# Cross attention with a mixture of experts: value work and projections moved earlier, fillers redistributed, fewer masks in the first group

## The chip, the cores and the metric

One Trainium2 chip, all 8 of its cores. Each core runs the same program on one batch element of its own, and the cores do not talk to each other. The time is device microseconds of the slowest core, so a single late core sets it.

## The reference

Each batch element has x (256 rows of 128) and a context (512 rows of 128). Cut to what matters:

```
xn = layernorm(x)
q, k, v = xn @ Wq.T, ctx @ Wk.T, ctx @ Wv.T            # 16 heads of 8 channels
attn = softmax(q k.T * 128**-0.5, axis=queries)        # over the 256 queries, for each key
attn = attn / sum over keys of attn
x = x + (attn v) @ Wo.T
top1 = argmax(layernorm(x) @ Wg.T)                     # 8 experts, one for each row
x = x + expert_top1(layernorm(layernorm(x)))           # 128 -> 32, gelu, -> 128
```

The softmax runs over the queries, so with keys on partitions and queries along the free axis its maximum and its sum are taken along a row, for each key and head.

## The kernel before

A *unit* is one head with one block of 128 keys against all 256 queries: a 128x256 score tile. There are 16 heads times 4 key blocks, 64 units. Two units fill one PSUM *bank* (128x512), so there are 32 banks, numbered m = 0 to 31. Heads are taken in four *groups* (i = 0 to 3) of four heads, 8 banks each; a group has two halves of two key blocks. In the second half of group 3 the units are ordered by head, elsewhere by head and then key block.

The queues are written out by hand, each engine working strictly in the order of its program:

- **TensorE** makes the scores of bank m into one of four PSUM buffers (`scores(m)`, L687 to L718), which it may do when ScalarE is done with bank m - 4. Behind certain banks hang *jobs*, in `jobs[m]`: the projections of q for group 1 (`project_q1`), of q for the other groups (`project_q`), of V (`project_v`, two halves), the products of the weighed values with the exponentials (`values(i, half, b)`, L725), and the preparation of the first expert layer (`first_layer`, `merge_wo`). *Fillers* (`keep_busy`) are products of constants whose result nobody reads.
- **VectorE** takes the row maximum of each bank (L508), and behind certain banks copies a projection out of PSUM (`make_q1`, `make_q`, `copy_v`, `copy_w1`) or takes reciprocals of the sums (`reciprocal_sums`).
- **ScalarE** takes the exponential of each unit and sums its row (L606). The sum of the units of the last half goes to PSUM for the first piece of `PIECES` and to SBUF for the others.
- **GpSimd** multiplies q by a mask for each head (a *mask block*, `q_block`), so that a product over all 128 rows gives the scores of one head; splits q and k in a high and a low part (`split_q`); and multiplies V by the reciprocal sums of a half group (`weigh(h)`, h = 0 to 6, in order). In group 0, two banks read 32 rows directly (`m < STRIPS`), without a mask.
- **SyncE** issues the transfers which move k and q of groups 1 to 3 to the partitions where they are needed; GpSimd's `spread_moved(i)` waits for those of q and makes the four mask blocks of group i.

The order on GpSimd matters for this change. It is, in the kernel before: two mask blocks of group 0, high part of k, two mask blocks of group 0, low part of k, q of group 1, four mask blocks of group 1, `split_q`, `weigh(0)`, `weigh(1)`, `w1_scaled`, and then

```
            spread_moved(2)
            weigh(2)
            w1_bias
            weigh(3)
            spread_moved(3)
```

and on TensorE `values(i, half, 0)` waits for `v_hat_ready` to reach `i * HALVES + half + 1`, which is the count of `weigh` steps done.

After bank 31 comes the tail: the last half's sums and values in pieces, the output projection, the second norm, the routing, and the expert layers (gelu, mask product `hid_m` on VectorE, second layer on TensorE).

## Time and profile before

| | |
|---|---|
| median of the runs | 52.74 us (52.64 to 52.84, 2 runs) |
| the profiled execution | 51.8 us |
| span of its slowest core (core 2) | 50.0 us |
| spans of the 8 cores | 48.8 to 50.0 us |
| busy on core 2: PE, DVE, ACT, POOL | 41.2, 33.5, 37.0, 20.1 us |

The span runs from the first to the last instruction of a core; the profiled execution's time has 1.8 us around it. It was 0.9 us shorter than the median of the runs. PE is TensorE, DVE VectorE, ACT ScalarE, POOL GpSimd. A product of float32 operands stands in the profile as two instructions.

### The profile page before, as it was taken

Reading aid. Unit: us, or ns where it says so; the run is one execution under the profiler, and the core shown is the slowest. Engines: PE = TensorE matmul, PEld = TensorE weight load, DVE = VectorE, ACT = ScalarE, POOL = GpSimd, SP = SyncE. Lnnn points to the kernel's source line nnn. Section 1 sums busy time; section 2 is a strip of 40 time slices with the busy share of each in tenths; the row PEclk is TensorE's granted clock in tenths of the full one; section 3 lists DMA queues with packets and bytes.
Section 4 is the critical chain, followed back from the end, with each engine's and each line's share of the span. In section 5 each row is a group of like instructions: output and inputs, shape, how many; then the busy total and the mean of one; then the engine's idle time right before and its main releaser. Section 6 shows DMA issues by size and latency. Waiting matters only on the chain.

```text
span 50.0 us, 1124 instructions; the slowest of 8 cores (48.8 to 50.0 us)
## 1 busy us (share of the span) xinstructions
PE 41.2 (82%) x339; PEld 28.0 (56%) x339; DVE 33.5 (67%) x95; ACT 37.0 (74%) x149; POOL 20.1 (40%) x50
## 2 busy tenths in 40 slices
PE   3999998959809679929999999999899989977800
PEld 4977885737509454314468465554657459764700
DVE  1044079999965999925664998997998371947320
ACT  0916339599999989998998699999999913509010
POOL 4865602999899790069607720120200000320000
PEclk9999999999999999999999999999999999999999
DMA  0592164004144322243210000000000000000012
GB/s 0 123 250 49 55 157 175 0 0 105 26 102 107 87 53 64 54 105 79 53 33 0 7 0 0 13 0 0 0 0 0 0 0 0 13 0 0 0 32 73
DMA packets 2134, 2.27 MB, mean 45 GB/s; under 512 B 456, under 2 KB 1616, under 8 KB 2128
## 3 DMA queue, kind: packets, MB, share of 16 engines
q1 hardware_dynamic: 1840, 2.06, 17.7%
q10 hardware_dynamic: 288, 0.13, 0.9%
q8 instruction: 3, 0.05, 0.4%
q14 instruction: 3, 0.02, 0.2%
HBM read 1.01 MB, written 0.13 MB: 23 GB/s over the span
## 4 chain that ended last, share of the span: by engine, by line
PE 36%; ACT 21%; issue 18%; DVE 13%; DMA 5%; POOLq 2%; POOL 1%; DVEq 0%
ACT expd L606 19%; PE scores L715 12%; PE o_acc L723 10%; DVE neg_max L508 5%; DMA x_sb<-x 5%; PE scores L638 2%; POOLq L77 2%; PE mixed_too L658 1%; PE mixed_too L849 1%; PE mixed L826 1%; PE scores L648 1%; DVE v_ones L443 1%; PE scores L633 1%; ACT hid L621 1%; DVE q_rows L422 1%
## 5 line engine op out<-in xcount | busy, mean ns | idle before, releaser
L606 ACT ACTIVATE expd<-scores,neg_max 128x256 f32<-128x256 f32 x63 | 27.4, 574 | 1.6 <-DVE neg_max L502 0.6
L508 DVE TENSOR_REDUCE neg_max<-scores 128x2 f32<-128x512 f32 x31 | 20.2, 677 | 4.1 <-PE scores L715 3.9
L606 ACT ACTIVATION_READ_ACCUMULATOR expd<-scores,neg_max 128x1 f32 x63 | 17.3, 280 | 0.0
L715 PE MATMUL scores<-q_block,k_rows 128*128 128x256 f32 x60 | 13.7, 321 | 3.0 <-ACT expd L606 2.8
L715 PEld LDWEIGHTS scores<-q_block,k_rows 128*128 128x128 f32 x60 | 8.9, 189 | 8.4 <-issue 8.2
L723 PE MATMUL o_acc<-expd,v_hat 128*32 128x256 f32 x128 | 10.1, 389 | 0.2 <-POOL v_hat L351 0.2
L314 POOL TENSOR_SCALAR q_block<-q_rows,key_pack 128x256 fp32r<-128x256 f32 x12 | 5.5, 478 | 4.5 <-DMA q_rows<-q_parts 4.4
L633 PE MATMUL scores<-const-bfloat16-1.0 128*128 128x128 bf16 x48 | 5.6, 263 | 1.8 <-ACT expd L606 1.1
L633 PEld LDWEIGHTS scores<-const-bfloat16-1.0 128*128 128x128 bf16 x48 | 4.2, 121 | 3.1 <-issue 2.6
L351 POOL TENSOR_TENSOR v_hat<-v_ones,recip_sum 128x72 f32<-128x72 f32 x7 | 2.1, 310 | 7.2 <-DVE recip_sum L449 6.8
L723 PEld LDWEIGHTS o_acc<-expd,v_hat 128*32 128x32 f32 x128 | 3.0, 108 | 2.9 <-POOL v_hat L351 0.5
L389 POOL TENSOR_TENSOR rstd<-var,minus_half 128x2 f32<-128x2 f32 x1 | 0.7, 705 | 7.4 <-DVE var L542 7.4
L333 POOL TENSOR_SCALAR q_block<-q_rows,key_pack 128x256 fp32r<-128x256 f32 x4 | 1.9, 478 | 2.6 <-DVE q_rows L422 2.6
L572 ACT ACT_TABLE_LOAD x1 | 1.3, 1283 | 1.2 <-PEq L897 1.2
L398 DVE BATCH_NORM_STATS2 stats<-x_sb 128x6 f32<-128x128 f32 x2 | 0.5, 285 | 2.2 <-DMA x_sb<-x 2.2
L411 DVE SCALAR_TENSOR_TENSOR k_rows<-k_hi,key_pack,scores 128x256 fp32r<-128x256 f32 x1 | 0.5, 481 | 1.7 <-ACT k_hi L576 1.7
L615 ACT ACTIVATE hid_raw<-scores 128x256 f32<-128x256 f32 x2 | 0.8, 383 | 1.1 <-PE scores L820 1.1
L344 POOL TENSOR_TENSOR k_parts<-k_all,k_parts 128x256 fp32r<-128x256 f32 x2 | 1.4, 736 | 0.0
L579 ACT ACTIVATE x_t<-scores 128x256 f32<-128x256 f32 x1 | 0.4, 383 | 1.3 <-PE scores L648 1.3
L617 ACT ACTIVATE onehot_t<-scores 8x256 f32<-8x256 f32 x1 | 0.4, 372 | 1.3 <-PE scores L831 1.3
L609 ACT ACT_TABLE_LOAD x1 | 1.3, 1283 | 0.0
L638 PE MATMUL scores<-key_pack,wk_rows 128*128 128x256 f32 x2 | 1.2, 715 | 0.0
(151 smaller groups left out, 64.2 us busy)
## 6 DMA issues: line engine op xcount, KB each, us to landing
k_rows<-k_parts SPq DMA_DIRECT2D x12, 64.0 KB, 2.0
ffn_pack<-ffn_in SPq DMA_DIRECT2D x1, 401.0 KB, 3.2
q_rows<-q_parts SPq DMA_DIRECT2D x8, 32.0 KB, 1.9
key_pack<-key_in SPq DMA_DIRECT2D x1, 197.5 KB, 2.7
x_sb<-x SPq DMA_DIRECT2D x1, 128.0 KB, 2.4
key_pack<-key_in SPq DMA_DIRECT2D x1, 128.0 KB, 4.0
wq_t<-query_in ACTq DMA_DIRECT2D x1, 64.0 KB, 2.7
wv_t<-value_in SPq DMA_DIRECT2D x1, 64.0 KB, 3.7
```

What stands on the lines that cost most here:

```text
L314: pool.tensor_scalar(q_block[:, i - 1, j, :], q_rows[:, i - 1, :].bitcast(F32), of_head[:, j:j + 1], 1.0, ALU.mult, ALU.mult).then_inc(s[f ...
L333: pool.tensor_scalar(q0_block[:, j, :], q0_rows[:, :].bitcast(F32), of_head0[:, j:j + 1], 1.0, ALU.mult, ALU.mult).then_inc(s["q_block_rea ...
L344: pool.tensor_tensor(k_parts[:, 1, KEY_HALVES[n]], k_all[:, KEY_HALVES[n]], k_parts[:, 0, KEY_HALVES[n]].bitcast(F32), ALU.subtract).then_ ...
L351: pool.tensor_tensor(v_hat[:, half_units(i, half), slot(i)].rearrange("p (j b) c -> p j b c", b=PAIR), v_ones[:, half * PAIR:(half + 1) * ...
L508: dve.tensor_reduce(neg_max[:, m * PAIR:(m + 1) * PAIR], S[m % RING][:, :].rearrange("p (b n) -> p b n", b=PAIR), AX.X, ALU.max, negate=Tr ...
L572: act.activation(warm[:, :], zero[:, :], ACT.Exp)
L606: act.activation(expd[:, u, :], scores_of(u), ACT.Exp, bias=neg_max[:, u:u + 1], scale=1.0, accum_out=sum_of(u)).then_inc(s["exps_done"], 1)
L609: act.activation(warm[:, :], zero[:, :], ACT.Gelu)
L633: pe.matmul(bank[:, 0:P], busy, busy, start=True, stop=True)
L638: pe.matmul((S[2], G)[n][:, 0:L // 2], wk_rows[:, :], ctx_t[:, KEY_HALVES[n]], start=True, stop=True).then_inc(s["k0_projected"], 1)
L715: ins = pe.matmul(scores_of(m * PAIR + b), k, q, start=True, stop=True)
L723: return pe.matmul(O[j * ROWS:(j + 1) * ROWS, 0:N], v_hat[:, u, :], expd[:, u, :], start=(l == 0 and i in (0, PACKED)), stop=(l == LB - 1 ...
```

## The change

- **Start.** 28 fillers instead of 21 before x is needed; the two fillers ahead of the first product of k are gone.
- **Fillers between banks.** The twelve of `FILL` are gone.
- **V.** Its two halves are projected after banks 3 and 5 (before: 6 and 8) and copied by VectorE after bank 6 (before: 9).
- **q of groups 2 and 3.** Projected after bank 7 and taken over by VectorE after bank 8 (before: 5 and 6).
- **Masks of group 0.** Heads 0 and 1 are read as 32 rows in both halves (banks 0, 1, 4, 5), so GpSimd makes two mask blocks instead of four.
- **Masks of group 1.** Two blocks, `weigh(0)`, the other two blocks, `split_q`, `weigh(1)`. Before: four blocks, `split_q`, `weigh(0)`, `weigh(1)`.
- **Value products** move to banks 9, 10; 12, 13; 15, 16; 19, 21; 24, 25; 28, 28. GpSimd's order from `w1_scaled` on is unchanged.
- **First layer** becomes two jobs: `first_layer` after bank 18, `first_bias` after bank 20; VectorE's copy after bank 21.
- **Pieces** of the last half: 4, 2, 1, 1 units instead of 2, 2, 2, 1, 1.
- **Tail.** The first mask product of the hidden layer is made in two halves of 128 columns, and the second layer starts on the first of them.

```diff
--- before.py
+++ after.py
@@ -33,7 +33,7 @@
 PARTS = 2
 HB = E * H // P
 EB = E // HB
-PIECES = (2, 2, 2, 1, 1)
+PIECES = (4, 2, 1, 1)
 SHARED = GROUPS * HALVES - 1
 STRIPS = 2
 PACKED = GROUPS - 1
@@ -42,19 +42,19 @@
 KEY_HALVES = (slice(0, L // 2), slice(L // 2, L))
 
 
-WARMUPS = 21
-BUSY = {"keys": 2, "normalise": 3, "copy_o_t": 5, "rstd": 8}
-
-FILL = {4: 2, 5: 2, 10: 2, 12: 2, 19: 2, 24: 2}
+WARMUPS = 28
+BUSY = {"normalise": 3, "copy_o_t": 5, "rstd": 8}
+
 PROJECT_Q1 = 2
-PROJECT_Q = 5
-PROJECT_V = (6, 8)
-COPY_V = 9
-FIRST_LAYER = 19
-COPY_W1 = 20
+PROJECT_V = (3, 5)
+COPY_V = 6
+PROJECT_Q = 7
+FIRST_LAYER = 18
+FIRST_BIAS = 20
+COPY_W1 = 21
 MERGE_WO = 23
 COPY_MERGED = 24
-VALUES = {(0, 0): (13, 14), (0, 1): (15, 16), (1, 0): (17, 18), (1, 1): (21, 22), (2, 0): (25, 26), (2, 1): (28, 28)}
+VALUES = {(0, 0): (9, 10), (0, 1): (12, 13), (1, 0): (15, 16), (1, 1): (19, 21), (2, 0): (24, 25), (2, 1): (28, 28)}
 COPY_O = 28
 TURN_O = 29
 NORMALISE = 31
@@ -144,7 +144,7 @@
         k_all = sb("k_all", [P, L])
         k_parts = sb("k_parts", [P, PARTS, L], F32R)
         q_rows = sb("q_rows", [P, GROUPS - 1, N], F32R)
-        q0_block = sb("q0_block", [P, TILES, N], F32R)
+        q0_block = sb("q0_block", [P, TILES - STRIPS, N], F32R)
         q_block = sb("q_block", [P, GROUPS - 1, TILES, N], F32R)
         v_ones = sb("v_ones", [P, LB, HEADS, C + 1])
         neg_max = sb("neg_max", [P, UNITS])
@@ -309,8 +309,8 @@
             pool.tensor_tensor(q_scale[:, :], scaled_var[:, :], minus_half[:, :], ALU.pow).then_inc(s["q_scale_ready"], 1)
             pool.memset(v_hat[:, UNITS // 2:, :], 0.0).then_inc(s["v_hat_zeroed"], 1)
 
-            def spread_heads(i):
-                for j in range(TILES):
+            def spread_heads(i, heads=range(TILES)):
+                for j in heads:
                     pool.tensor_scalar(q_block[:, i - 1, j, :], q_rows[:, i - 1, :].bitcast(F32), of_head[:, j:j + 1], 1.0,
                                        ALU.mult, ALU.mult).then_inc(s[f"q_block_ready_{i}"], 1)
 
@@ -328,17 +328,13 @@
 
             pool.wait_ge(s["keys_loaded"], 16)
             pool.wait_ge(s["q0_ready"], 1)
-            def spread_first(heads):
-                for j in heads:
-                    pool.tensor_scalar(q0_block[:, j, :], q0_rows[:, :].bitcast(F32), of_head0[:, j:j + 1], 1.0,
-                                       ALU.mult, ALU.mult).then_inc(s["q_block_ready_0"], 1)
-
-            spread_first(range(STRIPS, TILES))
+            for j in range(STRIPS, TILES):
+                pool.tensor_scalar(q0_block[:, j - STRIPS, :], q0_rows[:, :].bitcast(F32), of_head0[:, j:j + 1], 1.0,
+                                   ALU.mult, ALU.mult).then_inc(s["q_block_ready_0"], 1)
             pool.wait_ge(s["k_half_made"], 1)
             pool.tensor_copy(k_parts[:, 0, KEY_HALVES[0]], k_all[:, KEY_HALVES[0]]).then_inc(s["k_hi_ready"], 1)
             pool.wait_ge(s["k_made"], 1)
             pool.tensor_copy(k_parts[:, 0, KEY_HALVES[1]], k_all[:, KEY_HALVES[1]]).then_inc(s["k_hi_ready"], 1)
-            spread_first(range(STRIPS))
             for n in range(HALVES):
                 pool.wait_ge(s["k_hi_ready"], n + 1)
                 pool.tensor_tensor(k_parts[:, 1, KEY_HALVES[n]], k_all[:, KEY_HALVES[n]],
@@ -363,12 +359,13 @@
             pool.wait_ge(s["q1_rest_ready"], 1)
             pool.tensor_tensor(q_rows[:, 0, :], q1_rest[:, :], q1[:, :], ALU.add).then_inc(s["q1_ready"], 1)
             pool.wait_ge(s["q1_ready"], 1)
-            spread_heads(1)
-            split_q()
+            spread_heads(1, range(0, PAIR))
             pool.wait_ge(s["v_copied"], 1)
             pool.wait_ge(s["ones_filled"], 1)
             pool.wait_ge(s["v_hat_zeroed"], 2)
             weigh(0)
+            spread_heads(1, range(PAIR, TILES))
+            split_q()
             weigh(1)
             pool.wait_ge(s["ffn_loaded"], 16)
             pool.tensor_tensor(w1_scaled[:, :, :], w1, ln_scale.unsqueeze(2).to_broadcast([P, E, H]),
@@ -560,8 +557,9 @@
             dve.wait_ge(s["masks_spread"], 1)
             for a in range(HB):
                 dve.wait_ge(s["gelu_done"], a + 1)
-                dve.tensor_tensor(hid_m[:, a, :], hid[:, a, :], S[2][:, a * N:(a + 1) * N], ALU.mult).then_inc(
-                    s["hid_masked"], 1)
+                for cols in ((slice(0, P), slice(P, N)) if a == 0 else (slice(0, N),)):
+                    dve.tensor_tensor(hid_m[:, a, cols], hid[:, a, cols], S[2][:, a * N + cols.start:a * N + cols.stop],
+                                      ALU.mult).then_inc(s["hid_masked"], 1)
             dve.wait_ge(s["y_projected"], NB)
             dve.tensor_copy(y_sb[:, 1, :], x2_bank(1)[:, 0:D]).then_inc(s["y1_ready"], 1)
 
@@ -650,7 +648,6 @@
             pe.wait_ge(s["queries_loaded"], 16)
             pe.wait_ge(s["centre_ready"], 1)
             pe.matmul(S[1][:, 0:P], centre[:, :], wq_t[:, :], start=True, stop=True).then_inc(s["wq_centred"], 1)
-            keep_busy(S[3], BUSY["keys"])
             pe.wait_ge(s["wk_rows_ready"], 1)
             project_k0(0)
             pe.wait_ge(s["q_scale_ready"], 1)
@@ -694,7 +691,7 @@
                     pe.wait_ge(s[f"k_lo_moved_{i}"], 16 * PARTS)
                 if i == 0:
                     pe.wait_ge(s["q0_ready"], 1)
-                    need(pe, s["q_block_ready_0"], m + 1 - STRIPS if m < TILES + STRIPS else TILES)
+                    need(pe, s["q_block_ready_0"], m % TILES + 1 - STRIPS)
                 else:
                     pe.wait_ge(s[f"q_block_ready_{i}"], of_unit(m * PAIR + PAIR - 1)[1] + 1)
                 need(pe, s["exps_done"], PAIR * (m + 1 - RING))
@@ -702,14 +699,13 @@
                     pe.wait_ge(s["wq_c_ready"], 1)
                 if m == RING - 1:
                     pe.wait_ge(s["k_half_made"], 1)
-                keep_busy(S[m % RING], FILL.get(m, 0))
                 for b in range(PAIR):
                     i, j, l = of_unit(m * PAIR + b)
                     keys, rows = slice(l * P, (l + 1) * P), slice(j * ROWS, (j + 1) * ROWS)
-                    if m < STRIPS:
+                    if i == 0 and j < STRIPS:
                         k, q = k_rows[rows, 0, keys], q0_rows[rows, :]
                     elif i == 0:
-                        k, q = k_rows[:, 0, keys], q0_block[:, j, :]
+                        k, q = k_rows[:, 0, keys], q0_block[:, j - STRIPS, :]
                     else:
                         k, q = k_rows[:, i, keys], q_block[:, i - 1, j, :]
                     ins = pe.matmul(scores_of(m * PAIR + b), k, q, start=True, stop=True)
@@ -737,11 +733,14 @@
                     ins.then_inc(s["pv_done"], 1)
 
             def first_layer():
-                pe.wait_ge(s["w1_made"], 2)
+                pe.wait_ge(s["w1_made"], 1)
                 pe.wait_ge(s["q_made"], 1)
                 pe.matmul(G[:, 0:E * H], centre[:, :], w1_scaled[:, :, :].rearrange("p e h -> p (e h)"),
                           start=True, stop=True)
                 pe.matmul(G[:, E * H:E * H + E], centre[:, :], wg_t, start=True, stop=True)
+
+            def first_bias():
+                pe.wait_ge(s["w1_made"], 2)
                 for a in range(HB):
                     ins = pe.matmul(G[:, E * H + E + a:E * H + E + a + 1],
                                     w1_bias[:, a * EB:(a + 1) * EB, :].rearrange("p e h -> p (e h)"), ones[:, :],
@@ -769,6 +768,7 @@
                 after(PROJECT_V[half], project_v, half)
             after(PROJECT_Q, project_q)
             after(FIRST_LAYER, first_layer)
+            after(FIRST_BIAS, first_bias)
             after(MERGE_WO, merge_wo)
             for (i, half), banks in VALUES.items():
                 for b, m in enumerate(banks):
@@ -844,8 +844,8 @@
                 pe.matmul(x2_bank(t)[:, 0:D], onehot_t[:, t * P:(t + 1) * P], b2_sb[:, :], start=False, stop=False,
                           skip_group_check=True)
             for a in range(HB):
-                pe.wait_ge(s["hid_masked"], a + 1)
                 for t in range(NB):
+                    pe.wait_ge(s["hid_masked"], (t if a == 0 else NB) + 1)
                     ins = pe.matmul(x2_bank(t)[:, 0:D], hid_m[:, a, t * P:(t + 1) * P], w2[:, a, :], start=False,
                                     stop=(a == HB - 1), skip_group_check=True)
                     if a == HB - 1:
```

## Rows read from the trace of the kernel before

**Rows 1.** All cores: span in us and mean granted TensorE clock.

```profile
core 0: 49.9 us, clock 0.995
...
core 2: 50.0 us, clock 1.000
...
core 4: 49.6 us, clock 0.927
```

**Rows 2.** Timeline of ScalarE, core 2: start, length, instruction, idle before.

```profile
9.67 0.16 ACT L606 ACTIVATION_READ_ACCUMULATOR expd<-scores,neg_max 128x1 f32 x1
...
19.02 0.18 ACT L606 ACTIVATION_READ_ACCUMULATOR expd<-scores,neg_max 128x1 f32 x1
...
23.09 0.36 ACT L606 ACTIVATION_READ_ACCUMULATOR expd<-scores,neg_max 128x1 f32 x1
23.61 0.47 ACT L606 ACTIVATE expd<-scores,neg_max 128x256 f32<-128x256 f32 x1 [0.16 <-DVE neg_max L508]
...
28.07 0.47 ACT L606 ACTIVATE expd<-scores,neg_max 128x256 f32<-128x256 f32 x1 [0.38 <-DVE neg_max L508]
...
38.19 0.52 ACT L606 ACTIVATION_READ_ACCUMULATOR expd<-scores,neg_max 128x1 f32 x1
```

**Rows 3.** Timeline of TensorE, core 2, scores of banks 8 and 16.

```profile
15.06 0.47 PE L715 MATMUL scores<-q_block,k_rows 128*128 128x256 f32 x2 [1.55 <-ACT expd L606]
...
22.38 0.47 PE L715 MATMUL scores<-q_block,k_rows 128*128 128x256 f32 x2 [0.99 <-ACT expd L606]
```

**Rows 4.** Chain of waits, core 2, one step of value products.

```profile
22.85 0.57 PE o_acc L723 x8
```

**Rows 5.** Timeline of GpSimd, core 2, masks and weighing.

```profile
10.09 0.93 POOL L333 TENSOR_SCALAR q_block<-q_rows,key_pack 128x256 fp32r<-128x256 f32 x2
...
14.23 1.84 POOL L314 TENSOR_SCALAR q_block<-q_rows,key_pack 128x256 fp32r<-128x256 f32 x4
...
21.64 1.84 POOL L314 TENSOR_SCALAR q_block<-q_rows,key_pack 128x256 fp32r<-128x256 f32 x4 [2.88 <-DMA q_rows<-q_parts]
23.45 0.31 POOL L351 TENSOR_TENSOR v_hat<-v_ones,recip_sum 128x72 f32<-128x72 f32 x1
```

**Rows 6.** Timeline of GpSimd, core 1, masks of group 2.

```profile
20.74 1.84 POOL L314 TENSOR_SCALAR q_block<-q_rows,key_pack 128x256 fp32r<-128x256 f32 x4 [1.46 <-DMA q_rows<-q_parts]
```

**Rows 7.** Timeline of SyncE's queue, core 2, moves of q for group 2.

```profile
16.44 2.41 SPq L265 DMA_DIRECT2D q_rows<-q_parts  x4
```

**Rows 8.** Timeline of VectorE, core 2, bank 6, q, V.

```profile
13.04 0.64 DVE L508 TENSOR_REDUCE neg_max<-scores 128x2 f32<-128x512 f32 x1
13.60 0.41 DVE L433 TENSOR_TENSOR q_all<-scale,general 128x256 f32<-128x256 f32 x1
...
16.86 0.68 DVE L443 COPY v_ones<-o_acc 128x512 f32<-128x512 f32 x1
```

**Rows 9.** Timeline of TensorE, core 2, start.

```profile
0.76 2.40 PE L633 MATMUL scores<-const-bfloat16-1.0 128*128 128x128 bf16 x21 [0.76 <-PEq L897]
3.21 0.69 PE L648 MATMUL scores<-ident_logits,x_sb 128*128 128x128 f32 x2
...
4.57 1.22 PE L638 MATMUL scores<-key_pack,wk_rows 128*128 128x256 f32 x2
```

**Rows 10.** Timeline of TensorE, core 0, start.

```profile
3.65 0.69 PE L648 MATMUL scores<-ident_logits,x_sb 128*128 128x128 f32 x2 [0.49 <-DMA x_sb<-x]
...
6.87 1.06 PE L663 MATMUL mixed<-x_t,wq_rows 128*128 128x256 f32 x2
```

**Rows 11.** Timeline of TensorE, core 4, start.

```profile
3.49 0.69 PE L648 MATMUL scores<-ident_logits,x_sb 128*128 128x128 f32 x2 [0.32 <-DMA x_sb<-x]
...
4.85 0.70 PE L638 MATMUL scores<-key_pack,wk_rows 128*128 128x256 f32 x2
```

**Rows 12.** Stretches of core 4: busy (x) PE, PEld, DVE, ACT, POOL; clock; DMA.

```profile
15.10:18.40 3.30, 3.30 (x18) 2.95 (x16) 2.85 (x6) 2.81 (x13) 2.38 (x7) 0.50 0.32 76
```

**Rows 13.** Timeline of VectorE, core 2, mask products.

```profile
45.94 0.75 DVE L563 TENSOR_TENSOR hid_m<-hid,scores 128x256 f32<-128x256 f32 x2 [0.37 <-ACT hid L621]
```


## The prediction

> **What bounds the kernel now.** I read the spans of the cores first, then ScalarE's timeline on the slowest core, then TensorE, GpSimd and SyncE around each place where ScalarE had nothing to do. Cores 0, 2 and 4 end within 0.4 us of each other although their stories differ [rows 1], so all eight must be kept in view.
>
> On core 2 the 64 exponentials are the spine. The first ends at 9.83 us (9.67 + 0.16), the last at 38.71: 63 steps in 28.88 us [rows 2]. While work is there, units end 0.425 us apart: ten steps from 19.20 to 23.45 [rows 2]. A bank is 0.85 us. 63 x 0.425 is 26.8, so 2.1 us are lost. Reading the ends across each gap gives 0.35 us at banks 8 and 10, 0.8 at banks 16 to 19 (the first of these gaps is the start at 23.61), 0.65 at banks 20 and 21 (start at 28.07), and 0.3 in the startup and in the six units whose sums go to SBUF, which end 0.455 apart instead of 0.425 (inside the last six steps) [rows 2].
>
> Causes. Bank 8's scores start at 15.06 [rows 3], after the first mask block of group 1, which GpSimd begins at 14.23 and ends 0.48 later [rows 5]. Bank 16's scores start at 22.38 [rows 3], after the first block of group 2, begun at 21.64 when a q transfer landed [rows 5]. After that TensorE is late for all: scores with 0.57 us of value products behind them cost 1.0 us a bank [rows 4], more than ScalarE's 0.85, and the first layer adds 1.0 us before bank 20. From bank 21 to the end ScalarE is never short. The tail is a chain of small steps.
>
> **The change, part by part, on core 2.**
>
> *Start.* 21 fillers take 2.40 us [rows 9], about 0.105 each: the array runs at 1.2 GHz. 28 end 0.74 us later, so the transposes of x can begin at about 3.75, not 3.21 (core 2), 3.49 (core 4) or 3.65 (core 0) [rows 9, 10, 11]: 0.1 to 0.5 us later. Everything up to the first exponential hangs on them, through x_t and wk_rows on ScalarE. Against this stands the clock. Core 4's first k product takes 0.70 us, core 2's 1.22 [rows 9, 11], and core 0 still projects q at half speed, 1.06 us from 6.87 [rows 10]. Core 0 also had the longest idle ahead of x, 0.49 us. Filling it may raise the clock there before k instead of after q, worth some 1.2 us on that core: 0.5 on k as between cores 2 and 4, and as much again on the scale and q products behind it. Core 2 had no such idle; it loses 0.5 by the delay and, by my estimate, regains 0.2, since its clock rises at the same moment and less then runs slow: +0.3, bounds -0.7 and +0.5. The two fillers removed ahead of k cost nothing in themselves: k waits for wk_rows.
>
> By the Trainium skill (TensorE: Matmul & The Clock Gate, Part 4: PE-mode transpose), transposes don't count as work for the clock, and with the two fillers gone they are nearly all that stands between start and k. By the rows alone core 4 rose in spite of 0.32 us idle and transposes, so I give it only a rival.
>
> *Group 0.* Bank 4 no longer waits for a mask, but needs the same exponentials and has V ahead of it, so it comes when it did. GpSimd's second pair of blocks (10.09, 0.93 with overlap, 0.89 spacing [rows 5]) goes; the low part of k, its transfer and group 1's masks come 0.89 us earlier. Bank 8 then starts at about 14.2. VectorE: bank 6 at 13.04, V's copy behind it 0.6, banks 7 and 8, then q's take-over, in place of q at 13.60 and V at 16.86 [rows 8]. Every maximum is ahead of ScalarE. **The 0.35 us goes.**
>
> `values(0,0)` after bank 9: V is copied by 14.2, `weigh(0)` follows two mask blocks and is done at 14.6, before TensorE asks at 15.0. No wait.
>
> *q of group 2.* VectorE takes q over at 15.4 to 15.8, GpSimd splits it from 15.85: SyncE starts the four q transfers at about 16.25, against 16.44 [rows 7]. So what GpSimd gains on group 1 does not reach group 2: 0.2 us earlier.
>
> *The new wait.* `values(1,0)` now stands after bank 15, and needs `weigh(2)`. GpSimd makes `weigh(2)` only behind all four mask blocks of group 2: 1.81 us from the first block to it, and 0.31 for itself [rows 5]. Queued behind the waiting product on TensorE is bank 16, whose own mask would be ready after the first block. Core 1 waits 1.46 us for the same transfers where core 2 waits 2.88 [rows 5, 6]; six of the eight cores are like core 1. With such a landing: blocks from 21.64 - 1.4 - 0.2 = 20.05, `weigh(2)` done 22.17, products 22.2 to 22.8, bank 16 at 22.8. From there the rows of before apply: scores at 22.38, exponential at 23.61, 1.23 later [rows 2, 3]. ScalarE gets bank 16 at 24.0, but without any loss would have ended bank 15 at 9.83 + 31 x 0.425 + 0.1 = 23.1. Loss with the refill of its pipeline: 1.0 us, +0.1 for bank 17. With core 2's own landing (20.05 + 1.4) it is 2.5. Bounds: 0 if the backlog covers it, 2.5.
>
> *After bank 16.* Products on 19 and 21 and a split first layer leave six banks at some 4.6 us of TensorE against 5.1 of ScalarE. The old 0.8 and 0.65 us go, if the clock is full. Bias and merge wait for nothing late. The removed fillers here were 0.1 to 0.2 us each on TensorE and are inside those 0.65.
>
> *Pieces.* Two of six units sum to PSUM: 2 x 0.03 = -0.06. *Tail.* The two mask products take 0.75 us [rows 13]; the second layer can start 0.14 us earlier, but its last operand comes 0.1 later: -0.1, bounds 0 and -0.2.
>
> **Sum.** Core 2 with its own slow landing: +0.3 - 0.35 - 0.8 - 0.65 + 2.5 - 0.16 = +0.84. With a landing as on core 1: +0.3 - 1.8 + 1.1 - 0.16 = -0.56. A core whose landing was early before never lost the 0.8, so it has at most 0.35 + 0.65 = 1.0 to gain against 1.1, and with start and tail ends at about +0.2, less the 1.2 of the clock on core 0. Two of eight landings were slow in the execution shown, and the slowest core counts, so I take the first: 50.0 + 0.8, or 51.8 + 0.8 = 52.6 for that execution. The median lay 0.9 above it: **53.4 us**.
>
> **Rivals.**
>
> *Both even out* (the likeliest sum without a slow landing on a late core). The q landing varies from run to run. With core 1's landing everywhere, cores 0 and 2, which end last, gain 0.5 and more and the others lose 0.2; the slowest is then some 0.5 earlier: 52.2. For it: six of eight cores.
>
> *The new wait is hidden.* If `weigh(2)` comes before ScalarE's backlog ends, only gains stay: -1.1 (banks 8 to 21 on a typical core, tail included) to -1.7: 51.3. For it: the backlog at bank 15 is 2.5 us. Against: the sum above passes it by 1.0.
>
> *The clock falls at the new wait* (slower). TensorE has nothing from the end of bank 15 (20.7) to 22.2. On core 4 the granted clock is 0.50, 1.2 GHz, from 15.1 to 18.4 us [rows 12], and before it stood the idle ahead of bank 8, which was of this length (1.55 us on core 2 [rows 3]). At half speed a bank with products takes nearly 2 us against ScalarE's 0.85, just when no backlog is left. Of a stretch like core 4's 3.3 us half is lost, 1.7, less 0.5 of slack: 1.2 on top of 53.4, 54.6. It decides if the fall comes before bank 21. For it: the fillers between banks are gone and the idle is longer. Against: cores 0 and 2 kept their clock through the same gap [rows 1].
>
> *The clock rises later at the start.* With the fillers ahead of k gone a core projects k and q at half speed as core 0 did, and adds the 0.5 of delay: 0.8 on top: 54.2.
>
> **Chances.** Forecast (53.4) 0.35, evened out (52.2) 0.20, hidden (51.3) 0.15, clock falls (54.6) 0.22, clock rises late (54.2) 0.08. Range 51.7 to 54.7, from the hidden case to the clock's fall. About 2% is what a measurement of this kernel can tell from none: 51.7 and 53.8. Faster: 0.12 of the hidden and 0.03 of the evened case, 0.15. Slower: 0.24 of the two clock cases and 0.07 of the forecast, 0.31. Within: 0.54.
>
> **What would show it.** Transposes of x near 3.75 on all cores. Bank 8 near 14.2 less the shift of the start, with no gap of ScalarE at units 16 and 20. TensorE idle for 1.5 to 2 us behind bank 15, ended by `weigh(2)` (v_hat, L351) and not by a mask block; ScalarE's single large gap at unit 32, about 1 us, 2 or more on a core with a late landing; none at unit 40. I am wrong if that gap is absent, if TensorE's clock is 0.5 behind it, or if the clock now rises early on every core so that the start gains over 0.5 us.

## The result and the profile after

The changed kernel takes 56.0 us (median of 12 runs, 55.45 to 56.66), the kernel before on the same chip 52.78 (10 runs, 52.09 to 53.29): ratio 1.065, 95% interval 1.058 to 1.071. It is **slower**, by 1.3 us more than the top of the range. The profiled execution took 55.87 us. In this and all further ratios, runs in which one half of the cores was disturbed are left out, so a median of all runs can lie above its ratio, and where too few were left no ratio is given.

Spans and granted clocks of three of the eight cores, as in [rows 1]:

```profile
core 0: 51.9 us, clock 0.963
...
core 3: 54.1 us, clock 0.937
core 4: 53.8 us, clock 0.967
```

I read core 3, the slowest. The page's row of the granted clock, in 40 slices of 1.35 us, and two of its groups (busy time and mean, then the idle time before them and what ended it):

```profile
PEclk9999999999999999975555799999999999999999
...
L604 ACT ACTIVATE expd<-scores,neg_max 128x256 f32<-128x256 f32 x63 | 27.2, 648 | 5.4 <-DVE neg_max L505 4.8
...
L719 PE MATMUL o_acc<-expd,v_hat 128*32 128x256 f32 x128 | 11.2, 428 | 3.8 <-POOL v_hat L347 3.8
```

Value products waited 3.8 us for `v_hat`, 3.6 of them at one place, and the clock fell right there. TensorE's timeline of core 3: start, length, tiles, idle before.

```profile
3.70 0.64 PE L646 MATMUL scores<-ident_logits,x_sb 128*128 128x128 f32 x2
...
14.53 1.06 PE L711 MATMUL scores<-q_block,k_rows 128*128 128x256 f32 x4 [0.21 <-DMA k_rows<-k_parts]
...
19.64 1.06 PE L711 MATMUL scores<-q_block,k_rows 128*128 128x256 f32 x4
24.31 1.08 PE L719 MATMUL o_acc<-expd,v_hat 128*32 128x256 f32 x8 [3.61 <-POOL v_hat L347]
25.32 0.80 PE L711 MATMUL scores<-q_block,k_rows 128*128 128x256 f32 x2
26.05 1.08 PE L719 MATMUL o_acc<-expd,v_hat 128*32 128x256 f32 x8
...
28.08 1.05 PE L738 MATMUL general<-w_scaled,centre 128*128 128x256 f32 x2
```

Bank 8 starts at 14.53 and waits 0.21 where it waited 1.55 [rows 3]. Banks 14 and 15 are done at 20.7. Then nothing runs until `values(1,0)` starts at 24.31, with bank 16 queued behind it until 25.32. Eight value products now take 1.08 us; at the full clock they took 0.64.

GpSimd on the same core, as in [rows 5]; then SyncE's queue with its q transfers, as in [rows 7]:

```profile
14.74 0.31 POOL L347 TENSOR_TENSOR v_hat<-v_ones,recip_sum 128x72 f32<-128x72 f32 x1
...
22.15 1.84 POOL L314 TENSOR_SCALAR q_block<-q_rows,key_pack 128x256 fp32r<-128x256 f32 x4 [3.84 <-DMA q_rows<-q_parts]
23.95 0.31 POOL L347 TENSOR_TENSOR v_hat<-v_ones,recip_sum 128x72 f32<-128x72 f32 x1
```

```profile
16.67 2.37 SPq L265 DMA_DIRECT2D q_rows<-q_parts  x4
```

`weigh(2)` (23.95) stands behind four mask blocks, and these behind a q transfer that lands 5.48 us after its first issue (22.15 - 16.67). In the kernel before, six cores had 3.8 us and two (2 and 3) 5.2 and 4.85. Here all eight have 4.9 to 5.6.

ScalarE on core 3, as in [rows 2], and the granted clock by stretch (columns as in [rows 12]), for cores 3 and 0:

```profile
22.42 1.00 ACT L604 ACTIVATE expd<-scores,neg_max 128x256 f32<-128x256 f32 x1
...
26.88 0.47 ACT L604 ACTIVATE expd<-scores,neg_max 128x256 f32<-128x256 f32 x1 [3.40 <-DVE neg_max L505]
...
28.62 0.47 ACT L604 ACTIVATE expd<-scores,neg_max 128x256 f32<-128x256 f32 x1 [0.78 <-DVE neg_max L505]
```

```profile
20.80:24.10 3.30, 0.00 (x0) 0.00 (x0) 0.67 (x2) 2.68 (x14) 1.95 (x5) 0.93 0.30 71
24.10:27.50 3.40, 3.19 (x20) 1.35 (x21) 0.69 (x1) 0.62 (x3) 0.73 (x2) 0.50 0.11 29
```

```profile
24.10:27.50 3.40, 3.40 (x18) 2.42 (x18) 2.05 (x4) 1.83 (x9) 0.71 (x2) 0.51 0.05 12
```

From unit 31 (22.42) to unit 32 (26.88) is 4.46 us where a unit takes 0.41. What such a step takes over 0.41 is called the **gap** at the unit below; here it is 4.05. On core 3 the clock is down to 0.50 (1.2 GHz) as the products begin. On core 0 the first products still run at full speed and the stretch at 0.51 follows them. All eight cores show such a stretch, begun between 22.1 and 26.3 us: 3.4 us long on five, 6.8 on cores 3, 5 and 7.

I compare kernels below by the **exponential stretch**, the time from the start of the first exponential to the start of the last on a core. It is free of the start and of the tail. Before: 27.4 to 28.5 us. After: 30.2 to 32.0.

The tail, core 3: GpSimd and the rest are as before, and the second layer starts on the first half of the mask product. VectorE's mask products and the second layer's first products:

```profile
49.71 0.81 DVE L561 TENSOR_TENSOR hid_m<-hid,scores 128x128 f32<-128x128 f32 x3 [0.38 <-ACT hid L619]
```

```profile
50.06 0.49 PE L849 MATMUL mixed_too<-ffn_pack,hid_m 128*128 128x128 f32 x2
```

They follow in 0.35 us, where core 2 before needed 0.47, from the 45.94 of [rows 13] to this row:

```profile
46.41 0.49 PE L849 MATMUL mixed_too<-ffn_pack,hid_m 128*128 128x128 f32 x2 [0.26 <-DVE hid_m L563]
```

### The profile page after: what moved, and what is told of

Same layout as the page of the kernel before. It is cut to its first block, busy times and chain, and to the rows that moved or that the text cites. A ratio compares the mean times of both kernels' runs of the same rounds, so it can differ in the third digit from the quotient of the medians.

```text
span 54.1 us, 1105 instructions; the slowest of 8 cores (51.6 to 54.1 us)
## 1 busy us (share of the span) xinstructions
PE 44.0 (81%) x332; PEld 29.6 (55%) x332; DVE 33.4 (62%) x94; ACT 36.6 (68%) x149; POOL 19.2 (36%) x48
## 4 chain that ended last, share of the span: by engine, by line
PE 30%; DVE 20%; issue 16%; ACT 11%; DMA 7%; POOL 5%; SPq 3%; POOLq 1%; DVEq 0%
DVE neg_max L505 11%; ACT expd L604 8%; PE o_acc L719 7%; PE scores L711 7%; DMA q_rows<-q_parts 7%; PE scores L631 6%; POOL q_block L314 3%; SPq L265 3%; PE scores L636 2%; PE general L738 2%; PE mixed_too L849 1%; POOLq L77 1%; PE mixed L826 1%; PE mixed_too L655 1%; DVE v_ones L440 1%
## 5 line engine op out<-in xcount | busy, mean ns | idle before, releaser
L604 ACT ACTIVATION_READ_ACCUMULATOR expd<-scores,neg_max 128x1 f32 x63 | 19.9, 354 | 0.0
L719 PE MATMUL o_acc<-expd,v_hat 128*32 128x256 f32 x128 | 11.2, 428 | 3.8 <-POOL v_hat L347 3.8
L314 POOL TENSOR_SCALAR q_block<-q_rows,key_pack 128x256 fp32r<-128x256 f32 x12 | 5.5, 478 | 3.9 <-DMA q_rows<-q_parts 3.8
L631 PE MATMUL scores<-const-bfloat16-1.0 128*128 128x128 bf16 x41 | 4.2, 283 | 0.8 <-PEq L897 0.8
L332 POOL TENSOR_SCALAR q_block<-q_rows,key_pack 128x256 fp32r<-128x256 f32 x2 | 0.9, 480 | 2.7 <-DVE q_rows L419 2.7
L711 PE MATMUL scores<-q_rows,k_rows 32*128 32x256 f32 x7 | 1.4, 322 | 0.2 <-DVE q_rows L419 0.2
L681 PE MATMUL o_acc<-wv_t,key_pack 128*128 128x128 f32 x8 | 1.4, 297 | 0.2 <-ACT expd L604 0.2
```

The costliest lines, as they stand in the source:

```text
L314: pool.tensor_scalar(q_block[:, i - 1, j, :], q_rows[:, i - 1, :].bitcast(F32), of_head[:, j:j + 1], 1.0, ALU.mult, ALU.mult).then_inc(s[f ...
L604: act.activation(expd[:, u, :], scores_of(u), ACT.Exp, bias=neg_max[:, u:u + 1], scale=1.0, accum_out=sum_of(u)).then_inc(s["exps_done"], 1)
L631: pe.matmul(bank[:, 0:P], busy, busy, start=True, stop=True)
L681: ins = pe.matmul(O[:, l * P:(l + 1) * P], ctx_t[:, l * P:(l + 1) * P], wv_t[:, :], start=True, stop=True)
L711: ins = pe.matmul(scores_of(m * PAIR + b), k, q, start=True, stop=True)
L719: return pe.matmul(O[j * ROWS:(j + 1) * ROWS, 0:N], v_hat[:, u, :], expd[:, u, :], start=(l == 0 and i in (0, PACKED)), stop=(l == LB - 1 ...
```

## The experiments

Line numbers move by a line or two between kernels. Each kernel ran on one chip in turn with the kernel before. "After +" means an edit of the changed kernel.

### Undo one part: value products of (1,0) back behind banks 17 and 18

```diff
-VALUES = {..., (1, 0): (15, 16), ...
+VALUES = {..., (1, 0): (17, 18), ...
```

> The changed kernel with the products of group 1's first half back behind banks 17 and 18; all else as changed. Theory A (the order: TensorE waits for weigh(2) behind four mask blocks, and the fallen clock is a consequence of that idle): the wait ahead of bank 16 shrinks to the first mask block, ScalarE's gap at unit 32 falls from 2.8 to 4.2 us to under 1 us, no core or few show the clock at 0.5 in mid-kernel, time near 52.5 us. Theory B (the clock falls because the fillers between banks are gone, wherever the products stand): most cores still show 0.5, time 54 us or more. Theory C (the later landing of q alone): ScalarE's gap at unit 32 shrinks by no more than the 1.8 us of three mask blocks and stays over 1 us, time 53.5 to 54 us.

57.38 us (56.22 to 57.75) against 52.71, with no ratio: **no better** than the change (its profiled execution took 56.22 us, that of the change 55.87). TensorE, core 3, the one core whose clock held:

```profile
22.05 0.93 PE L711 MATMUL scores<-q_block,k_rows 128*128 128x256 f32 x4 [1.66 <-ACT expd L604]
23.49 0.64 PE L719 MATMUL o_acc<-expd,v_hat 128*32 128x256 f32 x8 [0.51 <-POOL v_hat L347]
...
24.40 0.59 PE L738 MATMUL general<-w_scaled,centre 128*128 128x256 f32 x2
```

Bank 16 no longer waits for `weigh(2)`, but the idle ahead of it is still 1.66 us (late landing), the products wait 0.51 behind bank 17, and bank 18 carries products and first layer together. The clock fell on seven cores, for 6.8 us on six; their idle ahead of bank 16 was 1.7 to 2.2 us. The exponential stretch is 28.1 on core 3 and 30.1 to 31.2 on the rest. The 52.5 us expected under theory A failed, and the time is in the range of theory B. Undoing the place alone doesn't undo the loss: work has been moved ahead, TensorE still runs dry ahead of bank 16, and it loses its clock there without any wait for `weigh(2)`.

### Make weigh(2) ahead of the mask blocks of group 2

```diff
-            spread_moved(2)
             weigh(2)
+            spread_moved(2)
```

> The changed kernel with weigh(2) ahead of the four mask blocks of group 2 on GpSimd; the products stay behind bank 15. Theory A: the products no longer wait, TensorE has work until about unit 24 of ScalarE, and only the first mask block holds bank 16: gap at unit 32 under 0.7 us, time about 52.2 us, no more than e1. Theory B: clock at 0.5 on most cores all the same, 54 us or more. Theory C: gap at unit 32 over 1 us.

53.0 us (52.28 to 55.8) against 52.71, with no ratio: 3 us of the change are back. TensorE on core 3 (clock held) and on core 0 (fell):

```profile
20.12 0.64 PE L719 MATMUL o_acc<-expd,v_hat 128*32 128x256 f32 x8
21.84 0.47 PE L711 MATMUL scores<-q_block,k_rows 128*128 128x256 f32 x2 [1.08 <-POOL q_block L314]
```

```profile
22.51 0.47 PE L711 MATMUL scores<-q_block,k_rows 128*128 128x256 f32 x2 [1.41 <-ACT expd L604]
22.91 1.06 PE L719 MATMUL o_acc<-expd,v_hat 128*32 128x256 f32 x8
```

The products now run before the idle, which shrinks from 3.1 to 3.8 us to 0.9 to 1.5. The exponential stretch is 26.9 to 27.4 on the five cores that kept their clock, 28.7 on the three (0, 5, 6) that lost it for 3.4 us. These three had the longest idles, 1.36 to 1.45 us; the five others had 0.89 to 1.33. So with the products behind bank 15 the order on GpSimd decides most of the loss, the wait itself and what it does to the clock together.

### Hold the clock through the wait

```diff
+                    if (i, half) == (1, 0):
+                        pe.wait_ge(s["q_made"], 1)
+                        keep_busy(G, 60)
```

ahead of the wait of `values` for `v_hat`, in the changed kernel: the wait is kept and filled with 60 products of constants.

> The changed kernel with 60 fillers ahead of the wait for weigh(2) behind bank 15, so that TensorE is busy through the idle. They take about 3.4 us and end before weigh(2) on most cores. This parts the wait from the clock. Theory A: the clock stays at 1.00, ScalarE's gap at unit 32 stays at about 2.5 us, but those at units 34, 38 and 40 go; time 54.0 to 54.5 us. If the clock is nearly all of the loss: below 53.3 us. If it is none of it: 56 us.

53.63 us (53.46 to 55.02), ratio 1.017 (1.009 to 1.026). TensorE and the stretches of core 1:

```profile
20.18 3.71 PE L631 MATMUL general<-const-bfloat16-1.0 128*128 128x128 bf16 x60
23.81 0.64 PE L719 MATMUL o_acc<-expd,v_hat 128*32 128x256 f32 x8
```

```profile
20.00:24.00 4.00, 4.00 (x66) 3.82 (x70) 1.11 (x2) 3.12 (x16) 2.61 (x6) 1.00 0.32 78
24.00:27.00 3.00, 3.00 (x28) 1.82 (x20) 1.77 (x4) 1.31 (x5) 0.27 (x2) 1.00 0.08 22
```

The clock stays at 1.00 on every core. On this core the products start 0.3 us after `weigh(2)`, which was done at 23.50; on the others 0.05 to 0.5 after it, where 0.05 is what they need without fillers in between. ScalarE has one large gap, 3.2 to 3.5 us at unit 32 (0.17 at unit 34), and an exponential stretch of 29.3 to 29.7. Against 56.0 this puts **2.4 us on the clock alone**, or up to 2.7 if the fillers' own 0.3 is taken off, and leaves 53.3 to 53.6 for the wait with late landing. The time lies between the two that were expected, 54.0 and more by theory A and below 53.3 if the clock were nearly all. This kernel differs from the changed one in nothing but what TensorE does while it waits.

### The moved products alone, in the kernel before

```diff
-VALUES = {..., (0, 1): (15, 16), (1, 0): (17, 18), ...
+VALUES = {..., (0, 1): (15, 16), (1, 0): (15, 16), ...
```

> The kernel before with only the products of group 1's first half moved from banks 17 and 18 to 15 and 16. Its fillers, masks and V stay. Theory A: TensorE waits for weigh(2) ahead of bank 16; with the early landing of before the gap at unit 32 is 1.2 to 2 us, the clock falls on some cores; time 54 to 55.5 us. Theory B: the fillers keep the clock, 53 us. Theory C: the landing is as before, so no loss: 52.8 us.

54.72 us (53.06 to 57.22, five runs), ratio 1.008 (0.997 to 1.018): no difference shown. TensorE, core 2:

```profile
21.87 0.64 PE L723 MATMUL o_acc<-expd,v_hat 128*32 128x256 f32 x8
23.55 0.64 PE L723 MATMUL o_acc<-expd,v_hat 128*32 128x256 f32 x8 [1.05 <-POOL v_hat L351]
```

The same wait on `v_hat`, but only 1.05 us, since TensorE comes later to it and the landing is 3.8 us on all cores. The gap at unit 32 is 1.1 on seven cores and the gaps at units 36 to 42 of before are gone, but 0.6 stands at unit 34. Only core 1 lost its clock, and that ahead of bank 16 (at 14.7 us). The new wait by itself is nearly paid for. It is dear where the rest of the change brings TensorE to it early, and all the more where q lands late.

### The new start alone, in the kernel before

28 fillers in place of 21, and no fillers ahead of k.

> The kernel before with only the start changed: 28 fillers up to x, none ahead of k. It issues five more products, ten instructions, ahead of the scores. Theory A (the start is a small lottery): first exponential between 8.9 and 9.8 us where the clock rises by 7 us, 10.3 to 11.3 where it rises later, time 52.3 to 53.3 us. Theory D (the late landing of q comes from a block of instructions that TensorE fetches over the same transfer engines, 16 KB at a fixed place in its program): that fetch comes 0.3 to 0.8 us earlier in relation to the first exponential than before, and more than two cores show q's landing at 4.8 us or later; against it: landing stays 3.8 us on six cores.

53.3 us (52.59 to 54.36), ratio 1.008 (1.002 to 1.014). GpSimd, core 1:

```profile
21.52 1.84 POOL L314 TENSOR_SCALAR q_block<-q_rows,key_pack 128x256 fp32r<-128x256 f32 x4 [3.13 <-DMA q_rows<-q_parts]
```

The start was not what moved. The q of group 2 was issued at 16.04 and lands 5.48 us later; on all eight cores it is now 5.1 to 5.7 where six of eight had 3.8 before. The exponential stretch is 28.4 to 29.0. What changed beside it is a read of 16 KB on the queue of instructions: it falls at 18.9 to 19.9 us, inside the transfer. The DMA queues in a window over the transfer's end, for core 3 of the changed kernel (19.2 to 21.2), then core 2 of before (19 to 21), then core 1 of before (16.9 to 20.7), each queue with packets, MB and share of 16 engines:

```profile
q1 hardware_dynamic: 115, 0.11, 21.6%
q8 instruction: 1, 0.02, 4.5%
```

```profile
q1 hardware_dynamic: 117, 0.11, 23.0%
q8 instruction: 1, 0.02, 3.7%
```

```profile
q1 hardware_dynamic: 267, 0.24, 24.6%
```

Core 1, the early one, has no such row between the issue and the landing. I compared the landing with the start of this read in all 14 kernels of this study, 8 cores each. In 59 of the 112 cases the landing took 4.7 to 5.7 us, and in every one of them the read began 1.7 to 3.5 us after the first q issue. In 46 it took 4.1 us or less, and the read began before that issue (32 cases) or 3.25 us and more behind it (14; the two bands overlap by 0.2 us). The other seven lie between (4.31 us, with the read right at the issue) or can't be read from GpSimd, which came later than the data (six, at most 4.6).

### The start undone, in the changed kernel

21 fillers and the two ahead of k again.

> The changed kernel with the start of before: 21 fillers, and two ahead of k. Theory A: the gap at unit 32 and the clock stay as in the changed kernel, time 55.5 to 56.5 us. If the start were to blame: 54 us or less. Theory D: the fetch comes later by some 0.4 us; on cores where it starts after about 10.5 us behind the first exponential, q lands 3.8 us after its issue and the gap at unit 32 is 1.2 us smaller.

56.16 us (56.03 to 56.27), ratio 1.068 (1.060 to 1.076): as slow as the change. The read moved to 15.4 to 17.7 us on six cores and the landing went down to 3.9 to 4.3 on five of these. Even so the clock fell on seven of eight cores, for 6.8 us on four. Core 3 kept it, with an exponential stretch of 28.1 against the 29.2 to 31.5 of the others. So the start is no part of the loss. The slowest core (2) still had a late landing, 4.7 us, so the time says little about an early one. The cores do: of the five with an early landing four lost their clock all the same, and have stretches of 29.2 to 30.6.

### The fillers between banks put back, in the changed kernel

```diff
+FILL = {4: 2, 5: 2, 10: 2, 12: 2, 19: 2, 24: 2}
...
+                keep_busy(S[m % RING], FILL.get(m, 0))
```

> The changed kernel with the twelve fillers between banks back in their old places. Theory A: none of them stands between bank 12 and bank 19, so the idle behind bank 15 stays and the clock falls all the same: 55.5 to 56.5 us. Theory B (fewer fillers, lower clock): the clock stays up on most cores, 54 us or less.

54.23 us (53.78 to 56.14), ratio 1.031 (1.012 to 1.049). GpSimd and TensorE, core 2:

```profile
21.31 1.85 POOL L315 TENSOR_SCALAR q_block<-q_rows,key_pack 128x256 fp32r<-128x256 f32 x4 [2.18 <-DMA q_rows<-q_parts]
```

```profile
23.48 0.64 PE L721 MATMUL o_acc<-expd,v_hat 128*32 128x256 f32 x8 [2.15 <-POOL v_hat L348]
```

The read moved to 15.3 to 16.7 us on all cores and the landing is 3.8 on all eight (21.31 against a first issue at 17.49). TensorE's idle is 2.1 to 2.3 instead of 3.1 to 3.8, and this still cost the clock on six cores; of the cores with the same 2.15 us some fell and two did not. Both expectations missed: the clock fell, but the time came down with the earlier landing. Their exponential stretches are 29.4 (3.4 us at half speed) and 30.5 to 30.8 (6.8 us), against 28.0 on the two that kept it. **A fall of 3.4 us costs 1.4 us and one of 6.8 us costs 2.5 to 2.8.**

### weigh(2) first, and the clock held ahead of bank 16

26 products of constants ahead of bank 16, on top of the reordered GpSimd.

> The changed kernel with weigh(2) ahead of the masks of group 2, and 26 fillers (about 1.5 us) ahead of bank 16's wait for its mask. If the three cores of the earlier run with weigh(2) first were late only by their clock: clock 1.00 on all, first to last exponential 27.0 to 27.4 us on all cores, time 51.5 to 52.3 us, the best so far. If fillers only take time: 53 us.

52.14 us (51.38 to 53.01), ratio 0.978 (0.966 to 0.990): faster than both kernels, though whether by 2% isn't settled. No clock fell, and the exponential stretch is 27.4 on every core, with 1.25 us at unit 32. I took this gap for the late landing. The next run showed that it was not.

### The same with the fillers between banks

> The kernel with weigh(2) first and 26 products of constants ahead of bank 16, and with the twelve fillers between banks put back. Theory: the landing of the group-2 q transfer depends on whether the 16 KB fetch of instructions falls inside it, and the fillers move that fetch ahead of the transfer. Then the landing takes 3.8 us on all cores instead of 4.9 to 5.4, ScalarE's gap at unit 32 falls from 1.25 to 0.2 or less, the stretch from first to last exponential from 27.4 to about 26.5, and the kernel takes 51.0 to 51.5 us, ratio to the kernel before 0.97. Rival 1: the 26 products ahead of bank 16 now end after the mask and hold it up: the gap stays at 0.5 to 1 us and the time at 52. Rival 2: the fetch is not the cause, the landing stays at 5 us and the time at 52.1 or above.

53.13 us (51.65 to 53.37) against 53.31, with no ratio. My forecast of 51.0 to 51.5 failed, and rival 1 held as to the cause; its gap of 0.5 to 1 us was too small. GpSimd and TensorE on core 3, then GpSimd on core 4:

```profile
19.96 1.84 POOL L315 TENSOR_SCALAR q_block<-q_rows,key_pack 128x256 fp32r<-128x256 f32 x4
```

```profile
20.61 1.70 PE L632 MATMUL general<-const-bfloat16-1.0 128*128 128x128 bf16 x26
22.12 0.48 PE L716 MATMUL scores<-q_block,k_rows 128*128 128x256 f32 x2
```

```profile
20.88 1.85 POOL L315 TENSOR_SCALAR q_block<-q_rows,key_pack 128x256 fp32r<-128x256 f32 x4 [0.99 <-DMA q_rows<-q_parts]
```

On core 3 the mask is there at 20.44 (19.96 + 0.48), but the 26 products of constants run until 22.1. On core 4 the landing is late by 1 us, and its gap at unit 32 is the same 1.25. The fillers that guarded the clock were themselves the bound, and an early landing gains nothing behind them. Within this one kernel the link of read and landing stands again: cores 4, 5 and 6 have the read at 17.8 to 18.4 and the landing at 4.8 to 4.9, the other five have the read ahead of the transfer and a landing of 3.9 or less.

### Moved products and weigh(2) first, in the kernel before

> The kernel before with two edits: the value products of (1,0) behind banks 15 and 16 instead of 17 and 18, and weigh(2) ahead of the group-2 mask blocks. Theory: where the products stood at 15 alone they made a gap of 1.1 us at unit 32 because weigh(2) came behind four mask blocks; with weigh(2) first the gap is that of the mask alone, 0 to 0.3 us with the landing of 3.8 us, the gaps at units 34 to 38 go, the stretch from first to last exponential is 27.0 to 27.4 us, and the kernel takes 51.8 to 52.4. Rival: the loss was the load behind bank 16, not the wait: then gaps of together 1 us stay at units 32 to 36, and the time is that of the kernel before or above, 52.8 to 53.5.

52.78 us (52.19 to 53.28) against 53.31, ratio 0.985 (0.976 to 0.995). The exponential stretch is 27.0 to 27.5, and the 1.1 us at unit 32 of the run without the reordering has become 0 to 0.37. This is 0.4 to 1 us better than before, though the spread of the start hides much of it: five cores had a first exponential later than 10.8 us. The expected 51.8 to 52.4 us was missed, and so was the end of the gap at unit 34: 0.5 to 0.6 stays there.

### The change with weigh(2) first and the fillers between banks, nothing ahead of bank 16

> The changed kernel with weigh(2) ahead of the group-2 mask blocks and the twelve fillers between banks put back; no products of constants ahead of bank 16. In the two kernels that had 26 of these the gap at unit 32 was 1.25 us on every core, with a landing of 4.9 us as with one of 3.8: the 26 products ran from 20.6 to 22.1 behind the value products, while the first mask block was ready at 20.4. Theory: they, not the mask, were the gap. Without them bank 16 starts at about 20.7 with the landing of 3.8 us, the gap at unit 32 is 0 to 0.2 us, the stretch from the first to the last exponential 25.9 to 26.3, TensorE is never idle long enough for its clock to fall, and the kernel takes 51.0 to 51.8, ratio 0.96 to 0.975. Rival 1: the clock falls on some cores behind bank 16 even so, and these have a stretch of 27.4 to 28.8: ratio 0.98 to 1.0. Rival 2: the transfer now lands late again, since the fetch of instructions comes elsewhere: gap 0.7 to 1.3, ratio 0.98.

50.98 us (50.61 to 52.32, six runs) against 53.14, **ratio 0.957 (0.950 to 0.964)**: 4.3% faster than the kernel before. Core 2's TensorE and GpSimd, and the page's row of the clock (core 4):

```profile
20.30 0.64 PE L721 MATMUL o_acc<-expd,v_hat 128*32 128x256 f32 x8
20.96 0.47 PE L713 MATMUL scores<-q_block,k_rows 128*128 128x256 f32 x2
```

```profile
19.94 0.31 POOL L348 TENSOR_TENSOR v_hat<-v_ones,recip_sum 128x72 f32<-128x72 f32 x1 [1.91 <-DVE recip_sum L447]
20.23 1.84 POOL L315 TENSOR_SCALAR q_block<-q_rows,key_pack 128x256 fp32r<-128x256 f32 x4
```

```profile
PEclk9999999999999999999999999999999999999985
```

`weigh(2)` is ready before the products ask, the mask before bank 16 asks, and TensorE hardly pauses. ScalarE has no gap over 0.15 us up to unit 48 and an exponential stretch of 26.4 to 26.6 on all eight cores. No clock falls before the tail. The fillers do two things here that no run parts: they keep TensorE at work, and the read of instructions comes ahead of the transfer, so all eight landings are early.

### The same with 8 products of constants ahead of bank 16

> The same with 8 products of constants ahead of bank 16 instead of 26. Theory: they take 0.5 us at full clock and end before or just at ScalarE's need, so the gap at unit 32 is 0 to 0.3 us and the time within 0.3 us of the kernel without them, 51.0 to 51.8. Rival: where the clock falls without them on some cores, these 8 prevent it, and this kernel is faster by 0.5 us or more than the one without.

50.77 us (50.55 to 52.52, seven runs), ratio 0.957 (0.951 to 0.963): the same. The gap at unit 32 is 0.2 on seven cores. On core 0, where the landing was 4.7 (the read fell inside it), it is 0.74. With the order right and the fillers between banks back, nothing ahead of bank 16 needs guarding. With the order alone three cores of eight still lost their clock.

## Why the prediction was wrong

The forecast was 53.4 (51.7 to 54.7), the result 56.0. By its steps:

- **Start.** The transposes start at 3.6 to 4.0 on all cores, as said (3.75). For core 2 the sum had +0.3, and it measured -0.7 (first exponential at 8.59, before 9.29), which is its lower bound, though one execution of each kernel can't part this from the spread of the start. Over all the profiles the new start has a median first exponential at 9.2 (80 cores), the old one at 9.6 (32 cores), and a clock that rises only after 8.3 us, with the first exponential behind 10.3, on 8 of 80 cores against 11 of 32. So the new start as a whole did no harm. By the rule on transposes weighed in the prediction (the Trainium skill, TensorE: Matmul & The Clock Gate, Part 4: PE-mode transpose) more cores should have been late, and the traces show fewer. This is no test of that rule, nor of the two fillers ahead of k, as the seven more ahead of x always came with their removal.
- **Group 0, -0.35.** The mechanism is right, the size is half of it: the start of unit 22 comes 9.1 us after the first exponential on every core, where core 2 before had 9.8, so 0.7 went. Bank 8 starts 4.9 us after the first exponential (14.53 - 9.67), where it was 5.8 on core 2, and the gaps at units 16 and 20 are gone on every core.
- **`values(0,0)` without a wait; q issued 0.2 earlier.** Right: 7.0 us after the first exponential (16.67 - 9.67), before 7.15 (16.44 - 9.29).
- **After bank 16, -0.8 and -0.65.** Right as to TensorE's load, at full clock: with the clock held nothing is lost behind unit 34, and in the best version nothing up to unit 48. In the change itself units 34, 38 and 40 lost up to 0.9, 0.5 and 0.4 us at half speed.
- **The new wait, +2.5 with a late landing.** Mechanism and place right: `weigh(2)` behind four mask blocks, `values(1,0)` ahead of bank 16. With the clock held the gap was 3.2 to 3.5, of which up to 0.4 are the fillers' own: about 2.8 to 3.5. ScalarE's backlog ran out sooner than I had it: it was added up with 0.425 us a unit, and a unit takes 0.411, which is 0.43 us over 31 units.
- **Pieces and tail, -0.16.** The second layer starts 0.12 earlier than it did, behind the mask product; from the start of the last exponential to the last issue of the output core 2 needs 10.03 us, before 10.10. The size is right, but it is too small for the total to show.
- **The landing.** The forecast took two late cores in eight and used the late one for the slowest. All eight were late. This cost the forecast little, as one late core was enough for it, but it took away the two rivals below 53.4.
- **The clock: the step that failed.** The sum came out at 53.3 to 53.6 with the clock held, next to the 53.4 of the forecast. Part of this is luck: the start and group 0 came out 1.0 and 0.35 us better than their terms on core 2, the new wait 0.3 to 1.0 worse. The fall of the clock stood outside the sum, as a rival of 0.22 priced at 1.2 us. It happened on all eight cores and costs 2.4 to 2.7. Three errors made it. First, I took the late landing for the sum but the early one for TensorE's idle: "nothing from the end of bank 15 (20.7) to 22.2" is the idle with the early landing. With the late landing of the same sum it is 20.7 to about 23.6, almost twice the 1.55 us that cores 0 and 2 had come through, so "against: cores 0 and 2 kept their clock through the same gap" spoke of another gap. Second, even for the early landing those two cores were no evidence. Cores 4, 5 and 7 of the kernel before had lost their clock behind that same idle of 1.54 to 1.56 us, the slowest of eight counts, and where the landing was early with the fillers back, TensorE was idle for 2.1 to 2.3 us and six cores fell. Third, the price halved the loss of a 3.3 us stretch and took 0.5 of slack off. Measured, such a stretch costs 1.4, and three cores had twice its length, at 2.5 to 2.8. The slowest core is one of those.

What caused what in the change, by the exponential stretch at full clock unless said: all parts in a good order 26.5; late landing with `weigh(2)` first 26.9 to 27.4; `weigh(2)` behind the masks with early landing 28.0; with late landing too 29.3 to 29.7 (up to 0.4 of it from the fillers); and with the clock falling 30.2 to 32.0. The gain that the change was made of, 1 us and more against the 27.4 to 28.5 of before, was there all the time under the new wait. To get it, two lines of GpSimd's order had to be swapped and the twelve fillers between banks put back; the swap alone gave 53.0 us, about the time of the kernel before.

Not settled: that the read of instructions delays the transfer was not tried by itself. It moved only together with the number of fillers, and not in one direction: five fewer at the start and twelve more between banks both moved it some 3 us earlier. Why the landing suffers only if the read falls in the second half of the transfer isn't shown either. The single landings point to what is on its way when the read begins. On core 3 of the change the read begins at 19.39, and the fourth of the four transfers, issued at 18.46, takes 3.5 us where the third took 1.9. On core 2 of the kernel with the clock held it begins at 20.03, and the second, issued at 18.60, takes 3.9.

## What to carry to other kernels

When consumers are moved ahead, list for each what its producer engine has queued ahead of the producer: here a small weighing step stood behind four masks that waited for a transfer. Price the idle of TensorE with the same landing that the sum uses, and count how many cores lost their clock behind an idle of that length: that one core survived it says little where the slowest of eight counts. Products of constants that guard the clock are a queue entry like any other: 26 of them covered the clock and held bank 16 up by 1.25 us on every core, 0.9 us of it still there at the end of the exponential stretch (27.4 against 26.5).

## What the runs showed of the hardware

- **The clock in the middle of a kernel.** Around 3.1 to 3.8 us of idle TensorE it fell on all eight cores (the change), around 1.7 to 2.2 on seven of eight (products at 17), and around 2.1 to 2.3 on six (fillers back). With `weigh(2)` first the three cores with 1.36 to 1.45 us lost it and the five with 0.89 to 1.33 kept it. In the kernel before three of eight lost it at bank 8, behind 1.54 to 1.56 us, and four of the five others had as much. With the new start alone none of eight did, with 0.9 to 1.4 ahead of bank 16, and none did where constants filled the idle. That waits in the middle of a kernel drop TensorE to 1.2 GHz is what the Trainium skill states of waits for DMA (TensorE: Matmul & The Clock Gate, HAM oscillation — how this bites in real kernels); the row at 0.50 agrees. The same idle had different outcomes on different cores of one execution, so it has to be taken as a chance for each core, and with eight cores one that falls is enough.
- **Instruction reads and transfers inside SBUF.** A 16 KB read on the instruction queue in the second half of a q transfer goes with a landing 0.9 to 1.9 us later than the 3.8 mostly seen otherwise. The Trainium skill (Runtime: NRT & Kernel Launch, Instruction fetch mechanics) states that a sequencer refills its program in 16 KiB blocks through a DMA queue and that this is mostly hidden. Blocks of that size are in the trace. What comes late with them here is the kernel's own transfer.
- **ScalarE's step.** Without gaps a unit takes 0.411 us (core 3 of the change, 31 units from 9.67 to 22.42), where the prediction read 0.425 from ten steps. It took the ends of two rows of [rows 2], 19.02 and 23.09, whose lengths had grown from 0.18 to 0.36; their starts are 4.07 us apart, 0.407 a unit. So the gain left to be had was 0.9 us larger (63 x 0.014) than it said.
